# Another order at both ends and at the change of phase of a conditioned mixture of low-rank experts

## What was changed

- ScalarE's queue loads tiles 0 and 1 of A, ahead of all else that it does; SyncE's queue loads 2 to 5 in one row and 6 and 7 behind the third load of x.
- The tiles of A are turned and evicted ahead of and between the first two conditions, with the PSUM banks shifted by two; the first weight is split earlier on ScalarE. On VectorE, the combination NT4 and the second weight's remainder move in among the later batches.
- The first pair has its own order of the eight batches; routes 2 and 3 move behind the first quarter of the first product.
- In the last pair, the transposes of the gates come behind the last quarter of the last product, and their copy and store later as well; the sixth down weight is split behind the last copies; one load of a down weight moves ahead of the first load of h.
- In the first row pair of the down phase, VectorE makes the adds 0 to 3 ahead of the last weight's remainder and of the second pair's gating; only the second pair's second product still waits for the gates' copy.
- The last output is stored in three parts as its adds are done.

```diff
-        BATCH = [(0, 0), (0, 1), (1, 0), (1, 1), (0, 2), (0, 3), (1, 2), (1, 3)]
+        BATCH = [[(0, 0), (0, 1), (1, 0), (0, 2), (1, 1), (0, 3), (1, 2), (1, 3)]]
+        BATCH += [[(0, 0), (0, 1), (1, 0), (1, 1), (0, 2), (0, 3), (1, 2), (1, 3)]] * (UPAIRS - 1)
...
+        def load_a(eng, m):
+            eng.dma_start(a_stage(m), lora_a.rearrange("k r d -> (k r) d")[m * P:(m + 1) * P, :]
+                          ).then_inc(a_landed[m], 16)
...
+            def store_last():
+
+                q = PAIRS - 1
+                rows = out_rows[q * 2 * P:(q + 1) * 2 * P, :].rearrange("(t p) d -> p t d", p=P)
+                for done, tile, first, end in ((5, 1, BANK, D), (6, 0, 0, D), (7, 1, 0, BANK)):
+                    sp.wait_ge(o_done, PROD * q + done)
+                    sp.dma_start(rows[:, tile, first:end], io[q % IOS][:, tile, first:end]
+                                 ).then_inc(stored[q % IOS], 16)
...
             load_x(0, 1)
-            for m in range(4):
-                load_a(m)
+            for m in range(2, 6):
+                load_a(sp, m)
             load_x(0, 2)
-            for m in range(4, MC):
-                load_a(m)
+            for m in (6, 7):
+                load_a(sp, m)
...
                 else:
+                    load_down_weights(1)
                     load_p(0)
                     spread_gates(0)
-                    load_down_weights(1)
...
-                store_gates(q)
+                if more:
+                    store_gates(q)
...
             load_down_weights(6)
+            store_gates(UPAIRS - 1)
...
-                store_out(q)
+                if q + 1 < PAIRS:
+                    store_out(q)
+                else:
+                    store_last()
...
         def _(act):
...
+            for m in (0, 1):
+                load_a(act, m)
             act.wait_ge(cond_in, 16)
             load_cond_weights(act, 0, 0, range(TILES // 2, TILES))
             for i in range(2):
                 router_hi(i)
-            batch(0, 0)
-            batch(0, 1)
             for m in range(4):
                 a_evict(m)
+            weights_hi(0, 0)
+            batch(0, 0)
+            for m in (4, 5):
+                a_evict(m)
+            batch(0, 1)
+            for m in (6, 7):
+                a_evict(m)
             batch(0, 2)
-            for m in range(4, MC):
-                a_evict(m)
-            weights_hi(0, 0)
             batch(0, 3)
             b_evict(0, 0)
             b_evict(0, 1)
+            weights_hi(0, 1)
             batch(0, 4)
-            weights_hi(0, 1)
...
                         for m in range(HK):
-                            if not more and j == 6 and m == 2:
-                                weights_hi(1, 5)
                             copy_out(p, m)
...
-                                if m == 0:
+                                if m == (0 if more else 3):
                                     gates_out(q)
...
+            weights_hi(1, 5)
             for j in range(4, PROD):
                 operand_hi(0, j)
             weights_hi(1, 6)
...
         def _(dve):
...
-            batch_lo(0, 0)
-            batch_lo(0, 1)
             for m in range(4):
                 a_evict(m)
-            batch_lo(0, 2)
-            for m in range(4, MC):
+            batch_lo(0, 0)
+            for m in (4, 5):
+                a_evict(m)
+            batch_lo(0, 1)
+            for m in (6, 7):
                 a_evict(m)
             a_combine(T1)
             weights_lo(0, 0)
-            batch_lo(0, 3)
+            for k in (2, 3, 4):
+                batch_lo(0, k)
             a_combine(T2)
-            a_combine(NT4)
-            batch_lo(0, 4)
-            weights_lo(0, 1)
...
                     if j == 0:
-                        for k in (5, 6, 7):
-                            batch_lo(q, k)
+                        batch_lo(q, 5)
+                        if q == 0:
+                            a_combine(NT4)
+                        batch_lo(q, 6)
+                        if q == 0:
+                            weights_lo(0, 1)
+                        batch_lo(q, 7)
                         rows_of(q, 0)
...
             operand_lo(0, 4)
-            for q in range(PAIRS):
+            add(0, 0)
+            operand_lo(0, 5)
+            operand_lo(0, 6)
+            for j in range(1, 4):
+                add(0, j)
+            weights_lo(1, 6)
+            gate(1)
+            combine(1, S1)
+            combine(1, S2)
+            operand_lo(1, 0)
+            operand_lo(1, 1)
+            add(0, 4)
+            operand_lo(1, 2)
+            combine(1, S3)
+            operand_lo(1, 3)
+            add(0, 5)
+            combine(1, S4)
+            operand_lo(1, 4)
+            operand_lo(1, 5)
+            operand_lo(1, 6)
+            add(0, 6)
+            for q in range(1, PAIRS):
                 more = q + 1 < PAIRS
                 add(q, 0)
-                if q == 0:
-                    operand_lo(0, 5)
-                    operand_lo(0, 6)
-                    weights_lo(1, 6)
...
         def _(pe):
...
             def turn_a(m):
                 pe.wait_ge(a_landed[m], 16)
+                if m == 1:
+                    pe.wait_ge(wr_lod, 2)
...
                         pe.wait_ge(t_add, 12 * UPAIRS)
-                        pe.wait_ge(gt_out, UPAIRS)
+                        if q == 1 and j == 1:
+
+                            pe.wait_ge(gt_out, UPAIRS)
...
+            for m in range(4):
+                turn_a(m)
             condition(0, 0)
+            for m in (4, 5):
+                turn_a(m)
             condition(0, 1)
-            pe.wait_ge(wr_lod, 2)
-            for m in range(4):
+            for m in (6, 7):
                 turn_a(m)
             route(0, 0)
             condition(0, 2)
             route(0, 1)
-            for m in range(4, MC):
-                turn_a(m)
             condition(0, 3)
-            route(0, 2)
             for half in range(2):
                 turn_b(0, half)
             condition(0, 4)
-            route(0, 3)
...
                         if j == 0 and m < 3:
                             condition(q, 5 + m)
-                            route(q, 4 + m)
+                            if q > 0:
+                                route(q, 4 + m)
+                            elif m == 0:
+                                route(q, 2)
+                                route(q, 3)
+                            else:
+                                route(q, 3 + m)
                         if j == 0 and m == 3:
+                            if q == 0:
+                                route(q, 6)
                             scores_by_rows(q, 0)
...
-                        if j == 6 and m == 0:
+                        if j == 6 and m == (0 if more else 3):
                             turn_gates(q)
```

More of the change, by code:

```diff
@@ L235, in split_at, with batch_block @@
             return 10 * (p // PROD) + 2 * (p % PROD - 2)
-        def batch_block(k):
-            gi, pair = BATCH[k]
+        def batch_block(r, k):
+            gi, pair = BATCH[r][k]
             return halves([[b11, b12], [b21, b22]][gi][pair // 2], pair % 2)
         def batch_split(r, k):
-            gi, pair = BATCH[k]
+            gi, pair = BATCH[r][k]
             return slot(PROD * r + pair // 2, pair % 2) if gi == 0 else tmp_hl
@@ L282, in load_cond_weights @@
                               ).then_inc(w_landed if r + gi == 0 else wp_landed[gi], 16)
+        def load_a(eng, m):
+            eng.dma_start(a_stage(m), lora_a.rearrange("k r d -> (k r) d")[m * P:(m + 1) * P, :]
+                          ).then_inc(a_landed[m], 16)
         @block.sync
         def _(sp):
-            a_rows = lora_a.rearrange("k r d -> (k r) d")
             def load_x(r, k):
@@ L309, in load_cond @@
                              .rearrange("(o b) -> o b", o=1)).then_inc(cond_next[r % 2], 16)
-            def load_a(m):
-                sp.dma_start(a_stage(m), a_rows[m * P:(m + 1) * P, :]).then_inc(a_landed[m], 16)
             def load_b(n):
@@ L509, in _ @@
             for i in range(IOS):
-                sp.wait_ge(stored[i], 16 * len(range(i, PAIRS, IOS)))
+                sp.wait_ge(stored[i], 16 * (len(range(i, PAIRS, IOS)) + (2 if i == (PAIRS - 1) % IOS else 0)))
         @block.gpsimd
@@ L549, in a_evict @@
                 nc.scalar.activation(lo_place([B11, T3][m // HK])[:, :, (m % HK) * P:(m % HK + 1) * P],
-                                     bank_a[:, 2 * m % 4, :].rearrange("p (j q) -> p j q", j=JB),
+                                     bank_a[:, (2 * m + 2) % 4, :].rearrange("p (j q) -> p j q", j=JB),
                                      ACT.Copy).then_inc(a_out[0], 1)
@@ L572, in batch @@
                     act.wait_ge(op_lod, 10 * r)
-                block_ = batch_block(k)
+                block_ = batch_block(r, k)
                 for i in range(2):
@@ L576, in batch @@
                 last.then_inc(y_kept, 1)
```

(21 more changed lines are left out.)

## The program it belongs to

```python
def cond(x, weights, condition):              # x [128, 64, 1024], weights [16, 64, 64]
    return einsum('bct,bcd->bdt', x, weights[condition])

def ffn(x, A, B, Wr):                         # A [64, 16, 1024], B [64, 1024, 16], Wr [64, 1024]
    xf = x.reshape(-1, 1024)                  # 8192 rows
    vals, idx = top_k(xf @ Wr.T, 16)
    G = zeros(8192, 64).at[rows, idx].set(softmax(vals))
    h = einsum('nd,krd->nkr', xf, A)
    return 2.0 * einsum('nkr,kdr->nd', h * G[:, :, None], B)

out = x + ffn(cond(x, weights, condition), A, B, Wr)
```

## Where the time went without the edit

| | |
|---|---|
| median of 3 runs | 1444.6 us (1443.92 to 1446.13) |
| profiled execution | 1442.69 us, its span 1441.0 us |
| busy, share of the span | TensorE 97%, weight loads 80%, VectorE 62%, ScalarE 34%, GpSimd 5% |
| chain that ended last | TensorE 91%, VectorE 4%, DMA 1%, ScalarE 1% |
| DMA, first 36 us (first slice of 40) | 244 GB/s |

### One profiled run, no edit

The page is one execution under the profiler, slowest core; times in us unless marked ns, Lnnn a source line. Parts: engine busy times, 40 slices in busy tenths (PEclk is TensorE's granted clock), DMA queues, the critical chain, the costliest instruction groups (busy, mean ns, idle before and its releaser), DMA issues.

```text
span 1441.0 us, 25015 instructions
## 1 busy us (share of the span) xinstructions
PE 1403.1 (97%) x9960; PEld 1149.0 (80%) x9960; DVE 896.1 (62%) x1468; ACT 495.8 (34%) x705; POOL 75.7 (5%) x134
## 2 busy tenths in 40 slices
PE   6899999999999999999999889999999999999998
PEld 5688888888888878888887768888888888888887
DVE  4694662843825627538357777777777777777773
ACT  5454426335344263353454322222222222222220
POOL 1210201102002011020000000000000000000000
PEclk9999999999999999999999989999999999999999
DMA  7215225133342153341427856666656666666651
GB/s 244 79 44 183 82 102 188 63 109 127 117 157 81 58 173 121 115 137 44 162 96 242 290 176 226 226 219 221 215 209 232 213 225 231 221 227 220 212 203 59
DMA packets 157522, 235.99 MB, mean 164 GB/s; under 512 B 9950, under 2 KB 120414, under 8 KB 155870
## 3 DMA queue, kind: packets, MB, share of 16 engines
q1 hardware_dynamic: 153246, 232.36, 46.6%
q0 software_dynamic: 3840, 1.97, 0.5%
q10 hardware_dynamic: 320, 0.07, 0.0%
HBM read 156.76 MB, written 77.59 MB: 163 GB/s over the span
## 4 chain that ended last, share of the span: by engine, by line
PE 91%; DVE 4%; DMA 1%; issue 1%; ACT 1%; SPq 1%; DVEq 0%; ACTq 0%
PE chain_a L1179 24%; PE bank_a L1142 23%; PE bank_bc L1142 16%; PE chain_c L1179 12%; PE chain_b L1179 6%; PE bank_bc L1080 5%; PE bank_bc L1094 3%; PE bank_bc L1095 2%; DMA w_f<-bt_dram 1%; DVE w L787 1%; DMA w_f<-w_dram 1%; DVE slot L812 1%; PE bank_bc L1056 0%; DVE w_f L767 0%; PE bank_bc L1102 0%
## 5 line engine op out<-in xcount | busy, mean ns | idle before, releaser
L1179 PE MATMUL chain_a<-w,op 128*128 128x512 f32 x1536 | 366.1, 391 | 8.2 <-issue 8.2
L1142 PE MATMUL bank_a<-slot,w 128*128 128x512 f32 x1536 | 367.5, 393 | 0.2
L1179 PEld LDWEIGHTS chain_a<-w,op 128*128 128x128 f32 x1536 | 289.7, 189 | 69.0 <-issue 8.6
L1142 PEld LDWEIGHTS bank_a<-slot,w 128*128 128x128 f32 x1536 | 287.1, 189 | 63.5 <-DVE slot L812 3.2
L1142 PE MATMUL bank_bc<-slot,w 128*128 128x512 f32 x1152 | 274.4, 395 | 7.5 <-DVE rows L757 4.7
L1142 PEld LDWEIGHTS bank_bc<-slot,w 128*128 128x128 f32 x1152 | 217.6, 190 | 54.0 <-DVE rows L757 5.1
L1179 PE MATMUL chain_c<-w,op 128*128 128x512 f32 x768 | 184.5, 389 | 0.0
L1179 PEld LDWEIGHTS chain_c<-w,op 128*128 128x128 f32 x768 | 144.1, 188 | 29.9
L913 DVE TENSOR_TENSOR io<-chain_a,io 128x512 f32<-128x512 f32 x128 | 88.3, 690 | 125.4 <-PE chain_a L1179 123.4
L662 ACT ACTIVATE op<-p 128x512 fp32r<-128x512 f32 x96 | 57.1, 627 | 302.9 <-DVE p L876 238.2
L662 ACT ACTIVATE op<-s 128x512 fp32r<-128x512 f32 x128 | 80.6, 632 | 151.5 <-PE chain_a L1179 74.8
(11 more groups left out here) (78 smaller groups left out, 1078.6 us busy)
## 6 DMA issues: line engine op xcount, KB each, us to landing
x_in<-in_x SPq DMA_DIRECT2D x64, 512.0 KB, 4.1
p<-h_dram SPq DMA_DIRECT2D x32, 1024.0 KB, 7.7
gt<-g_dram SPq DMA_DIRECT2D x256, 128.0 KB
io<-in_x SPq DMA_DIRECT2D x32, 1024.0 KB, 5.2
out<-io SPq DMA_DIRECT2D x32, 1024.0 KB, 3.9
h_dram<-out_t SPq DMA_DIRECT2D x96, 256.0 KB, 2.1
h_dram<-out_u SPq DMA_DIRECT2D x8, 1024.0 KB, 4.9
w_f<-in_L_ffn_A SPq DMA_DIRECT2D x8, 512.0 KB, 8.2
```

What stands on the lines that cost most here:

```text
L1142: last = nc.tensor.matmul(up_bank(j, m), w7[j][:, a, c, m * P:(m + 1) * P], o[:, b, c % 2, :], start=(first and c == 0 and i == 0), stop=( ...
L1179: last = nc.tensor.matmul(chain_of(q, j), o[:, a, kt, :], w[:, b, kt, :], start=(first and kt == 0 and i == 0), stop=(kt == HK - 1 and i = ...
```

## A guess before measuring

TensorE, busy 97% of the span, was taken as the bound, so only its gaps could be won. Minus 7, 4.5 and 1.8 us sum to about minus 13, giving 1431.5 us, range 1425.5 to 1438.

## Timing with the edit

The kernel now needs 0.93% less time.

The changed kernel took 1431.51 us (median of 4 runs, 1428.58 to 1432.83), against 1444.26 us for the kernel before, measured beside it: ratio of the two kernels' runs on record 0.9907, 95% interval 0.9889 to 0.9924 (the two medians alone give 0.9912). The profiled execution took 1431.66 us, with a span of 1430.0 us against 1441.0.

The account below looks back on a forecast made before the run.

Parts of the forecast that it names:

- minus 7 at the change of phase: Up to down phase: adds 1 to 3 made first let products five and six go on at once; minus 7 us.
- minus 4.5 at the start: Kernel start: A turned ahead of the conditions, two tiles in a second queue, last eviction some 3 us earlier; minus 4.5 us.
- minus 1.8 at the end: Kernel end: last store has 256 KB, not 1,024, taking 2.1 against 3.9 us; minus 1.8 us.
- The transposes of the gates: Change of phase: moved behind the last product, they win little, as the first add waits for the residual until 820.35.
- The order of the adds: Down phase: products five and six go on at once; the seventh waits about 3 us for add 4, near 835.
- that case: Change of phase: if the clock drops again, the gain is minus 5 us instead of minus 7.
- The router weights do come later: Start, slow side: ScalarE's loads delay router weights and first x, half clock loses 12 us; then 1449 us; slower 0.03.

## Afterwards

### Why the prediction was right in its sum and wrong in its parts

The time forecast was 1431.5 us, from minus 7 at the change of phase, minus 4.5 at the start and minus 1.8 at the end. 1431.51 us were measured; that they agree so closely is luck. The main cause of the gain is the change of phase: from the last pair's fifth up product to the second pair's second down product the changed kernel needed 61.0 us against 74.6, 13.6 us less, while the end gave 1.9 us and the start lost 4.55. With one of three parts of the change of phase undone at a time the kernel took 1437.7, 1435.4 and 1434.1 us, that is 6.2, 3.9 and 2.6 us more. The later split of the sixth down weight was not undone alone. The two errors of the forecast, 6.6 us too little at the change of phase and 9 us too much at the start, nearly cancelled.

The two terms also depend on each other, which a sum does not show. With the old start put back, TensorE reached the change of phase 4.9 us earlier, but that stretch took 64.7 us instead of 61.0: TensorE waited 2.71 us in place of 0.90 ahead of the third down product, and ran slowly behind it. So with the old start the change of phase gains 9.9 us, and 3.7 of the 13.6 us only give back what the late start had cost.

**The part that was not named: the load order of one weight.** The prediction passed over the load of the second down weight, which moved ahead of the first load of h and of the eight loads of its gates. It is the largest single effect: with this load alone put back, the kernel took 1437.7 us. SyncE then issues it at 768.7 instead of 762.8 us, ScalarE stands 8.2 us at that weight's split, in front of the next up products' operands, and TensorE waits 3.4 us and runs the product behind the wait in 13.9 us instead of 11.0. The kernel before had the same wait, 2.8 us ahead of the last pair's sixth up product, and its rows lead back to the load:

```profile
765.93 1.00 SPq L374 DMA_DIRECT2D w_f<-bt_dram  x1
...
776.45 1.92 ACT L610 ACTIVATE w<-w_f 128x2048 fp32r<-128x2048 f32 x1 [7.59 <-DMA w_f<-bt_dram]
...
787.44 12.75 PE L1142 MATMUL bank_bc<-slot,w 128*128 128x512 f32 x48 [2.79 <-DVE slot L812]
```

The forecast did not follow it back. The same three places in the kernel after:

```profile
762.77 0.40 SPq L374 DMA_DIRECT2D w_f<-bt_dram  x1
...
773.28 1.91 ACT L625 ACTIVATE w<-w_f 128x2048 fp32r<-128x2048 f32 x1
...
789.04 11.04 PE L1183 MATMUL bank_bc<-slot,w 128*128 128x512 f32 x48
```

**The transposes of the gates were mis-judged.** The prediction said that moving them behind the last product wins little, since the first add of the down phase waits for the residual until 820.35 us and the third product for that add. That time was taken as fixed. It was not, and the transposes themselves were part of what set it. The residual's buffer lies over a block of h of the last pair, so that its load waits until that block has been stored; in SyncE's written order it also stands behind the stores of the last product's first two quarters. In the kernel before the second of these quarters came behind the wait for the transposes, its store was issued at 811.7 us, and the residual's load at 812.4. In the changed kernel both quarters' stores were issued by 807.5; the block's store was issued at 803.7 (805.7 before), and the residual's load at 808.7, 5.0 us behind it. With the transposes put back it was issued at 811.0. The first add came at 817.0, and its limit was another, the split of the sixth down weight ahead of it on VectorE. The wait that the transposes cost stands in the trace of the kernel before, between the first quarter of the last product and the other three:

```profile
805.79 1.09 PE L1153 MATMUL bank_bc<-ident,gates_n 128*128 128x128 f32 x4 [2.73 <-DVE out_u L820]
```

In the kernel after, the last product runs without it:

```profile
799.92 11.05 PE L1183 MATMUL bank_a<-slot,w 128*128 128x512 f32 x48
...
811.16 3.02 PE L1222 MATMUL chain_a<-w,op 128*128 128x512 f32 x12
```

From the last up product to the first down product the changed kernel needs 11.2 us, the kernel before 15.8, and the changed kernel with the transposes put back 15.4.

**The order of the adds was read rightly, its wait to a tenth, but its price was not.** The forecast: the fifth product goes on at once, and the seventh waits about 3 us for the fifth add (add 4, counted from 0), which still stands behind the last weight's remainder, the next gating and two combinations. Measured: the fifth at 823.3 us, the wait of the seventh 3.05 us. It started at 832.0, where 835 was forecast, since the down phase as a whole began earlier than forecast. The clock did drop again behind the wait: 24 matmuls took 7.3 us against 5.6. The forecast had set minus 5 us for that case, not the minus 7 of its sum. Measured, the first row pair gave 4.4 us, and with the old order alone put back the fifth product waits 7.1 us and the kernel takes 1435.4 us, 3.9 more. The other 9.3 of the 13.6 us came in the stretches of the two parts above, for which the forecast had next to nothing.

**The start has the wrong sign.** The forecast was 4.5 us gained, from A being turned ahead of the conditions and two tiles being loaded by a second queue. The start lost 4.55 us, and with the old start alone put back the kernel took 1428.4 us, 3.1 less by the medians. The step that failed is the one from an earlier place on TensorE to an earlier time: it took the loads for granted. The third load of x waits until the first condition has read its buffer. That condition now stands behind four tiles of A, the load goes out at 18.35 us, and tiles 6 and 7 of A stand behind it in the same queue. DMA traffic falls from over 400 GB/s to 16 in between, TensorE waits 3.2 us for tile 6, and in the stretch around it the clock falls. Of the loads, the kernel before:

```profile
12.31 0.38 SPq L297 DMA_DIRECT2D x_in<-in_x  x1
12.74 2.09 SPq L312 DMA_DIRECT2D w_f<-in_L_ffn_A  x4
```

and the kernel after, with the wait for tile 6 and two stretches of its start:

```profile
18.35 0.38 SPq L300 DMA_DIRECT2D x_in<-in_x  x1
18.77 1.83 SPq L286 DMA_DIRECT2D w_f<-in_L_ffn_A  x2
...
24.84 3.68 PE L1079 MATMUL bank_a<-ident,w_f 128*128 128x128 f32 x16 [3.22 <-DMA w_f<-in_L_ffn_A]
```

```profile
20.00:28.00 8.00, 4.51 (x81) 4.22 (x80) 4.34 (x5) 5.28 (x9) 0.00 (x0) 0.71 0.93 309
28.00:36.00 8.00, 7.55 (x208) 5.87 (x209) 6.96 (x4) 4.54 (x8) 2.87 (x1) 0.86 0.38 119
```

(The stretches' rows: busy time of TensorE, weight loads, VectorE, ScalarE, GpSimd, then the granted clock, the DMA share and GB/s. The granted clock has two levels, 1.2 and 2.4 GHz; its mean is 0.71 and 0.86 of the higher one here, and 1.00 in both stretches of the kernel before.) With tiles 6 and 7 issued ahead of that x, the last quarter of the first pair's second product starts 5.35 us earlier, at 68.87 (69.67 in the kernel before), so this place in the queue accounts for the loss at the start. How much of it reaches the end is not settled: with that order the median was 2.8 us lower, within overlapping intervals. A second part is seen only in the trace: the first product starts 0.9 us later than before (37.36 against 36.49), two routes of about 0.9 us each now stand inside it, and, with route 6 (counted from 0) behind its last quarter, the transposes of the scores wait 1.6 us for ScalarE's copy, where there was no wait before; this was not tried alone.

**The router weights do come later, by 2.6 us (8.76 against 6.12), as the two tiles in ScalarE's queue are moved at the same time.** The Trainium skill's page "DMA: Bandwidth & Descriptors", section "Issuing engines are not separate DMA queues", says that transfers started by different engines run on the same DMA engines and interleave; this trace agrees, by those 2.6 us. With these two tiles loaded by SyncE behind the second x the router weights came at 6.08 us again, but tile 0 only at 13.3 us, and the kernel took 1433.7 us. The delay was not what cost the start: with tiles 6 and 7 ahead of the third x the router weights were still late (8.57 us), and the start was as early as before.

**The end was sized rightly:** with a last store of 256 KB in place of 1,024, 1.8 us were forecast and 1.9 measured, from the last add's start to the end of the span (5.1 us before, 3.2 after). It was not undone alone.

### What to carry to other kernels

A late load whose split stands in an engine's written order delays all that follows on that engine; look for the split that waits for a DMA, and move that load ahead of loads that nobody waits for yet. In an engine's queue of loads, issued in written order, a load that waits for a buffer holds back all loads behind it, so work that is moved ahead of the buffer's release moves those loads back. A sum that comes out right is no proof of its terms: compare the same instructions' start times in both traces, point by point.

### What was not expected of the hardware

Most waits of TensorE at the change of phase were followed by slow matmuls, but not all, and the length of the wait does not tell which. Twelve matmuls (2.88 us undisturbed) took 4.72 us after a wait of 7.09 us, 4.58 after 2.71 and 4.58 after 1.89 (the run with the second down weight late), but 2.97 after 2.18 (the run with the old order of adds). Twenty-four (5.60 undisturbed) took 7.30 us after a wait of 3.05 us in the changed kernel, and after the same wait 5.69 in the run with the second down weight late and 5.73 in the run with tiles 0 and 1 in SyncE's queue (granted clock 0.76 from 832 to 839 us in the changed kernel, 1.00 behind the wait in the two others). What sets the difference is not shown here. A time saved ahead of a stage with waits of its own was partly lost there: 4.65 us at the first down product were 1.2 us at the second pair's second product, in the run with the old start.
